# Expert results scattered with an add onto a stored residual, in place of a combine stage

**Profile.** One profiled execution on the slowest core, in us unless ns is written; L12 is line 12 of the kernel. 1 busy time (PEld: TensorE's weight loads), 2 busy tenths in 40 slices (PEclk: granted clock), 3 DMA queues, 4 the chain that ended last, 5 costly groups with the idle time before them and its releaser, 6 DMA issues. The chain is left out here.

```text
span 1101.8 us, 21880 instructions
## 1 busy us (share of the span) xinstructions
PE 924.1 (84%) x5698; PEld 561.1 (51%) x5698; DVE 870.8 (79%) x1963; ACT 564.4 (51%) x1085; POOL 739.0 (67%) x526
## 2 busy tenths in 40 slices
PE   4665598999999999999999998743999999999900
PEld 2433033344344443444344434333999999999800
DVE  7998667798878887888779886444989898899734
ACT  5333165666666666676666666511333333333334
POOL 4777056669888888889888988861555555555534
PEclk9989599999999999999999999956999999999955
DMA  3656433213332342224332320015777777777479
GB/s 115 186 158 185 118 85 96 68 40 107 103 86 66 94 112 79 72 82 115 88 89 63 106 82 12 17 60 170 214 218 219 218 218 218 217 218 217 140 201 263
DMA packets 111557, 143.72 MB, mean 130 GB/s; under 512 B 18208, under 2 KB 83616, under 8 KB 111520
## 3 DMA queue, kind: packets, MB, share of 16 engines
q1 hardware_dynamic: 102816, 125.31, 40.4%
q0 software_dynamic: 8704, 17.97, 4.7%
HBM read 107.02 MB, written 35.93 MB: 130 GB/s over the span
## 5 line engine op out<-in xcount | busy, mean ns | idle before, releaser
L688 POOL TENSOR_TENSOR weights<-weights,adj_T 128x1024 f32<-128x1024 f32 x128 | 318.2, 2506 | 102.4 <-ACT weights L771 100.7
L771 ACT ACTIVATE weights<-psum 128x512 f32<-128x512 f32 x512 | 287.6, 595 | 172.9 <-PE psum L1034 162.9
L943 DVE TENSOR_REDUCE minus_max<-psum 128x2 f32<-128x1024 f32 x256 | 305.5, 1212 | 19.2 <-PE psum L1047 18.6
L1201 POOL DMA_INDIRECT outs_by_choice<-block_out,row_of_result x144 | 158.1, 1098 | 141.4 <-issue 68.0
L1034 PE MATMUL psum<-q_stack,k_stack 98*128 98x512 bf16 x512 | 177.6, 390 | 17.0 <-ACT weights L771 15.3
L1047 PE MATMUL psum<-k_stack,q_stack 96*128 96x512 bf16 x512 | 160.7, 397 | 24.7 <-ACT four_ident L760 13.6
L1306 PE MATMUL psum<-block_T_parts,w_parts 128*128 128x256 f32 x1296 | 176.0, 291 | 2.9 <-DVE block_T_parts L1228 2.9
L1306 PEld LDWEIGHTS psum<-block_T_parts,w_parts 128*128 128x128 f32 x1296 | 161.0, 193 | 11.8 <-DVE block_T_parts L1228 6.5
L697 POOL DMA_INDIRECT rows_by_expert<-xn,row_index x128 | 127.5, 996 | 36.0 <-issue 34.9
L1032 PE MATMUL psum<-log_adj_T,four_ident 128*128 128x512 f32 x384 | 139.7, 475 | 0.5 <-ACT weights L771 0.2
L999 PE MATMUL psum<-weights,v_pad 128*32 128x512 f32 x1024 | 137.3, 608 | 1.9 <-POOL weights L688 1.9
(11 more groups left out here) (139 smaller groups left out, 1179.5 us busy)
## 6 DMA issues: line engine op xcount, KB each, us to landing
w_block<-w SPq DMA_DIRECT2D x72, 384.0 KB, 3.3
adj_T<-adjT SPq DMA_DIRECT2D x16, 1024.0 KB, 6.1
w_block<-w SPq DMA_DIRECT2D x72, 192.0 KB, 2.6
qk_parts_dram<-qk_parts SPq DMA_DIRECT2D x16, 768.0 KB, 4.1
q_stack<-qk_parts_dram SPq DMA_DIRECT2D x192, 64.0 KB, 2.2
k_stack<-qk_parts_dram SPq DMA_DIRECT2D x192, 64.0 KB, 2.2
block_rows<-rows_by_expert SPq DMA_DIRECT2D x72, 130.0 KB
results_of_choices<-outs_by_choice SPq DMA_DIRECT2D x32, 256.0 KB, 4.0
```

What stands on the lines that cost most here:

```text
L688: pool.tensor_tensor(ex[:, s % RING, :, :], ex[:, s % RING, :, :], adj[:, u, s % HALF // 2, :].unsqueeze(1).to_broadcast([P, 2, NODES]), A ...
L771: act.activation(ex[:, s % RING, h, :], ST[h], ACT.Exp, scale=DH ** -0.5).then_inc(exp_ready, 1)
L943: dve.tensor_reduce(mx[:, 2 * (1 - u) + g, col:col + 2], SM[s % 2], AX.X, ALU.max, negate=True).then_inc(max_done, 1)
L1201: pool.indirect_dma_start(outs_d[:, :], bass.IndirectOffsetOnAxis(ap=dest[:, q, t:t + 1], axis=0), yr[:, q, t, :], None).then_inc(y_out[q] ...
```

**Starting point.**

| | us |
|---|---|
| median of 3 executions | 1108.74 (1105.43 to 1109.52) |
| the profiled execution, its own time | 1103.97 |
| its span in the profile | 1101.8 |
| TensorE busy in the span | 924.1 (84%) |
| VectorE, GpSimd, ScalarE busy | 870.8 (79%), 739.0 (67%), 564.4 (51%) |
| one expert block to the next: starts of the first product on TensorE (1035.35, 1039.24) | 3.89 |
| DMA engines busy, 0 to 675 us (projections and attention) | 34% |
| DMA engines busy, 690 to 1020 us (mostly experts) | 63% |
| TensorE busy, 1035 to 1102 us | 9.6 of 67 |
| GpSimd: 144 scatters of results | 158.1, mean 1.10 each |

**Reference program.**

```python
x = x + gnn(layernorm(x), adj)       # attention with log(adj + 1e-6) as a bias
h = layernorm(x)
probs = softmax(h @ router_w.T)      # [8192, 8]
topk_probs, topk_idx = top_k(probs, 2)
gates = topk_probs / (sum(topk_probs) + 1e-9)
y_e = (silu(h @ w1[e].T) * (h @ w3[e].T)) @ w2[e].T
x = x + sum over the two chosen e of gates_e * y_e
```

**Modification.** The list of rows grows from 130 to 132 words: each row now carries its token number as an integer and both gates (the first, and the difference of the second from the first). SyncE stores each graph's residual into the output during attention. In the expert stage VectorE picks each row's gate, ScalarE multiplies by it as it copies the result out of PSUM, in two instructions of 128 columns in place of one of 256, and GpSimd scatters the gated rows with an add in the DMA, straight into the output. The rows of one expert are different tokens, so blocks of one expert may be in flight together; at a block that starts another expert the earlier blocks must have landed. That is kept in a table of semaphore values, three for each block, made by VectorE in the table step; GpSimd loads the three values into registers for each block and waits on them. Four blocks of rows behind the output, which empty rows add into, are stored first. The combine stage is gone.

```diff
-FIRST, TOKEN = HID, HID + 1
-WIDE = HID + 2
+FIRST, TOKEN, GATE = HID, HID + 1, HID + 2
+WIDE = HID + 4
+U32 = mybir.dt.uint32
+BACK = 3
...
+        fresh, need = self.fresh, self.need
+        L(dve.tensor_tensor(fresh[:, 1:NB], m.number[0:1, 1:NB], m.number[0:1, 0:NB - 1], ALU.not_equal))
+        L(dve.tensor_scalar(fresh[:, 1:NB], fresh[:, 1:NB], float(16 * SUB), None, ALU.mult))
+        L(dve.tensor_tensor(need[:, :, 1:NB], m.blocks[0:1, NB:].rearrange("p (k n) -> p k n", n=NB)[:, :, 1:NB],
+                            fresh[:, 1:NB].unsqueeze(1).to_broadcast([1, BACK, NB - 1]), ALU.add))
+        dve.tensor_scalar(m.wait_i[:, :, 1:NB], need[:, :, 1:NB], float(16 * SUB), None, ALU.max
+                          ).then_inc(self.tab_ready, 1)
...
-        sp.wait_ge(self.tab_ready, 1)
+        for q in range(DEEP):
+            sp.dma_start(self.out_d[TOKENS + q * BLOCK:TOKENS + (q + 1) * BLOCK, :].rearrange(
+                             "(p s) c -> p s c", s=SUB), self.empty[:, :, 0:HID]).then_inc(self.ends, 16)
+        sp.wait_ge(self.tab_ready, 2)
         for q in range(EARLY):
             w13_in(sp, self.m, self.w13_d, expert(sp, self.m, q), q)
-        sp.wait_ge(self.ends, 16 * (EXPERTS + 1))
-        sp.wait_ge(self.tab_ready, 2)
-
-
-def stage_attention(nc, m, adj_d, qk_d, rows_d, w13_d, w2_d):
+        sp.wait_ge(self.ends, 16 * (EXPERTS + 1 + DEEP))
+        sp.wait_ge(self.tab_ready, 3)
...
+                    if tail:
+
+                        wait_alone(sp, m, x1_ready, b)
+                        sp.dma_start(out_d[bass.ds((b - 1) * NODES, NODES), :].rearrange(
+                                         "(t p) c -> p t c", p=P),
+                                     m.x[:, bass.ds((b - 1) * TILES, TILES), :]).then_inc(x1_stored, 16)
...
+                        dve.tensor_tensor(top[:, :, 1], top[:, :, 1], top[:, :, 0], ALU.subtract)
                         dve.scalar_tensor_tensor(tsum[:, 1, :], psum_all[:, :], 1e-9, tsum[:, 0, :],
...
-                        dve.tensor_tensor(m.gates[:, bass.ds(c * TILES, TILES), :], top[:, :, 0:TOP],
+                        dve.tensor_tensor(xn[:, cu, :, GATE:GATE + TOP], top[:, :, 0:TOP],
...
                 def step(j, r, q):
-
-                    if q >= 2:
-                        wait_alone(pool, m, y_out[q - 2], 16 * SUB * (r + 1))
-                    else:
-                        wait_alone(pool, m, y_out[q + 2], 16 * SUB * r)
+                    for back in range(1, BACK + 1):
+                        if not isinstance(j, int) or j >= back:
+                            before = pool.value_load(m.wait_i[0:1, back - 1, bass.ds(j, 1)], min_val=16 * SUB,
+                                                     max_val=16 * SUB * (NB // DEEP))
+                            wait_alone(pool, m, y_out[(q - back) % DEEP], before)
                     wait_alone(pool, m, y_ready, j + 1 + 1)
-                    wait_alone(pool, m, dest_ready, j + 1)
                     for t in range(SUB):
                         pool.indirect_dma_start(
-                            outs_d[:, :], bass.IndirectOffsetOnAxis(ap=dest[:, q, t:t + 1], axis=0),
-                            yr[:, q, t, :], None).then_inc(y_out[q], 16)
-                every_block(step)(pool)
+                            out_d[:, :], bass.IndirectOffsetOnAxis(
+                                ap=dest[:, q, t:t + 1], axis=0),
+                            yr[:, q, t, :], None, compute_op=ALU.add).then_inc(y_out[q], 16)
+                for q in range(DEEP):
+                    step(q, 0, q)
+                with pool.Fori(1, NB // DEEP) as i:
+                    for q in range(DEEP):
+                        step(DEEP * i + q, i, q)
...
-                    dve.tensor_scalar(second[:, q, :], xr[:, q, :, FIRST], m.number[:, bass.ds(j, 1)],
-                                      float(TOKENS), ALU.not_equal, ALU.mult).then_inc(off_ready, 1)
-                    dve.wait_ge(off_ready, j + 1)
-                    if q % 2:
-
-                        dve.tensor_scalar(odd_empty[:, q, :], xr[:, q, :, FIRST], 0.0, float(BLOCK),
-                                          ALU.is_lt, ALU.mult)
-                        dve.tensor_tensor(second[:, q, :], second[:, q, :], xr[:, q, :, TOKEN], ALU.add
-                                          ).then_inc(token_ready, 1)
-                        wait_pos(dve, token_ready, 2 * r + q // 2 + 1)
-                        dve.tensor_tensor(dest[:, q, :], second[:, q, :], odd_empty[:, q, :],
-                                          ALU.add).then_inc(dest_ready, 1)
+                    if q:
+                        dve.tensor_scalar(odd_empty[:, q % 2, :], xr[:, q, :, FIRST], 0.0, -float(q),
+                                          ALU.min, ALU.mult).then_inc(picked, 1)
                     else:
-                        dve.tensor_tensor(dest[:, q, :], second[:, q, :], xr[:, q, :, TOKEN],
-                                          ALU.add).then_inc(dest_ready, 1)
+                        dve.sem_inc(picked, 1)
+                    dve.scalar_tensor_tensor(as_second[:, q % 2, :], xr[:, q, :, FIRST],
+                                             m.number[:, bass.ds(j, 1)], xr[:, q, :, GATE + 1],
+                                             ALU.not_equal, ALU.mult).then_inc(picked, 1)
+                    dve.wait_ge(picked, 2 * j + 2)
+                    if q:
+                        dve.tensor_tensor(dest[:, q, :], odd_empty[:, q % 2, :],
+                                          xr[:, q, :, TOKEN].bitcast(U32), ALU.add)
+                    else:
+                        dve.tensor_copy(dest[:, q, :], xr[:, q, :, TOKEN].bitcast(U32))
+                    dve.tensor_tensor(gate[:, q, :], as_second[:, q % 2, :], xr[:, q, :, GATE],
+                                      ALU.add).then_inc(gate_ready, 1)
                     dve.wait_ge(act_ready, j + 1 + 2)
                     wait_pos(dve, y_psum, j - 1)
...
-                        act.copy(yr[:, (q - 1) % DEEP, :, :],
-                                 Y[:, 0:SUB * HID].rearrange("p (s c) -> p s c", s=SUB)
-                                 ).then_inc(y_ready, 1)
+                        act.wait_ge(gate_ready, j)
+                        for t in range(SUB):
+                            last = act.activation(yr[:, (q - 1) % DEEP, t, :], Y[:, t * P:(t + 1) * P],
+                                                  ACT.Copy, scale=gate[:, (q - 1) % DEEP, t:t + 1])
+                        last.then_inc(y_ready, 1)
...
-def stage_combine(nc, m, outs_d, out_d):
-
-    with ExitStack() as ctx:
...
-        outs = nc.dram_tensor("outs_by_choice", [TOP * TOKENS + 2 * BLOCK, HID], F32).ap()
         stage_projections(nc, m, x, (wq, wk, wv, wo, bo, router, before, small, blocks), qk, adjT)
-        stage_attention(nc, m, adjT, qk, rows, w13, w2)
-        stage_experts(nc, m, w13, w2, rows, outs)
-        stage_combine(nc, m, outs, out)
+        stage_attention(nc, m, adjT, qk, rows, w13, w2, out)
+        stage_experts(nc, m, w13, w2, rows, out)
...
+    numbers = np.arange(N_BLOCKS)
+    done = [16 * SUB * np.maximum((numbers - back) // DEEP, 0) for back in range(1, BACK + 1)]
+    blocks = np.concatenate([numbers] + done).astype(np.float32)
```

More of the change, by code:

```diff
@@ L137, in place @@
     m.small = sb("small_constants", [P, 2 * EXPERTS + TILES])
-    m.blocks = sb("block_numbers", [P, N_BLOCKS])
-    m.gates = sb("gates", [P, GRAPHS * TILES, TOP])
+    m.blocks = sb("block_numbers", [P, (1 + BACK) * N_BLOCKS])
     m.seen = sb("seen_before", [P, 2, EXPERTS])
@@ L147, in place @@
     m.src_i = sb("read_row", [1, N_BLOCKS], mybir.dt.uint32)
+    m.wait_i = sb("stored_before", [1, BACK, N_BLOCKS], mybir.dt.uint32)
     m.w13_loaded = [sem(f"w13_loaded{q}") for q in range(DEEP)]
@@ L428, with __init__ @@
 class Tables:
-    def __init__(self, nc, ctx, m, rows_d, w13_d, w2_d, ex):
+    def __init__(self, nc, ctx, m, rows_d, w13_d, w2_d, out_d, ex):
         def sb(name, shape, dt=F32):
@@ L436, in __init__ @@
         E, NB, I32 = EXPERTS, N_BLOCKS, mybir.dt.int32
-        self.m, self.rows_d, self.w13_d, self.w2_d = m, rows_d, w13_d, w2_d
+        self.m, self.rows_d, self.w13_d, self.w2_d, self.out_d = m, rows_d, w13_d, w2_d, out_d
         self.empty = sb("empty_rows", [P, SUB, WIDE])
@@ L449, in __init__ @@
         self.src_f = sb("read_row_f", [1, NB])
+        self.fresh, self.need = sb("starts_expert", [1, NB]), sb("stored_before_f", [1, BACK, NB])
         self.end_i = sb("end_row", [1, E], mybir.dt.uint32)
@@ L458, in empty_rows @@
         pool.memset(empty[:, :, 0:FIRST], 0.0)
-        pool.memset(empty[:, :, FIRST:TOKEN], -1.0)
-        pool.tensor_scalar(empty[:, :, TOKEN], m.small[:, 2 * EXPERTS:2 * EXPERTS + SUB],
+        pool.memset(empty[:, :, FIRST:TOKEN], -float(BLOCK))
+        pool.memset(empty[:, :, GATE:WIDE], 0.0)
+        pool.tensor_scalar(empty[:, :, TOKEN].bitcast(U32), m.small[:, 2 * EXPERTS:2 * EXPERTS + SUB],
```

(72 more changed lines are left out.)

**Estimate beforehand.** TensorE was taken to set the expert stage's pace, 3.89 us a block, with the combine stage as pure tail. Removing 48 us of tail and adding 3 us of stores gave -45 us, so 1063 us, range 1053 to 1090 us.

**Effect.** Slower: a run takes 4.0% more time than it did.

The changed kernel takes 1155.39 us (median of 4 executions, 1143.59 to 1157.11) against 1107.09 us: a ratio of 1.0398, with an interval of 1.0357 to 1.0439. It is about 4% slower. The profiled execution took 1154.05 us, with a span of 1152.3 us.

A forecast was written before the change was run, and what follows sets the result against it.

The forecast's parts named there:

- The tail: End of the kernel: the combine stage, 48 us, goes; the interval from the last scatter's issue to 1053.67 us stays.
- The price of a scatter: Expert stage, GpSimd: a block's two scatters counted as 2.5 us, within TensorE's pace of 3.89 us a block.
- The waits at expert changes: Expert stage: waiting for a landing delays GpSimd by some 2 us, which four output buffers absorb.
- The register loads: Expert stage, GpSimd: three per block, 0.5 to 0.7 us each, pass under running scatters with little cost.
- The rival forecast: Expert stage: loads add to scatters, 5.4 us a block, 1.5 over TensorE's pace, about 1165 us; chance of slower 0.12.
- The additional stores and the table: Ahead of the first expert weights: four more stores add about 2 to 3 us on the path.
- Attention: Attention stage: the residual stores should hide, the DMA engines being a third busy; no cost counted.

**Why the prediction was wrong.**

The forecast was 1063 us, 45 us faster; the kernel became about 48 us slower. The main cause has two parts, each measured by itself. In the expert stage the scatter with an add takes GpSimd at least 1.55 us instead of 0.96. That leaves GpSimd no slack to make good the times at which it has to wait for earlier scatters to land: the stage takes 54 us more from the first to the last expert product, some 40 us of it with the waits at expert changes (blocks at which another expert begins) and the other 14 us, by the trace and the code, with waits at the stage's first blocks. In attention one additional VectorE operation shifts a larger one by 0.07 us, and in some graphs that one then waits for GpSimd: 35 us more. Against these 89 us stand 38 us that the kernel gained at its end. With the subtraction moved behind VectorE's larger operation and the rows written instead of added, the kernel took 1070.4 us; with the subtraction moved, the add kept and no waits at expert changes, 1078.6 us.

- **The tail.** Predicted: 48 us of combine stage go, and the interval between the last scatter and what follows it stays. The mechanism was right and its size was off: that interval stayed (4.8 us before, 5.2 us after), but the time from the start of the last expert product to the end fell by only 38.2 us. GpSimd had fallen four blocks behind, and eight scatters at 1.86 us from start to start stood behind that start.

- **The price of a scatter: a mis-sized term.** The prediction took 2.5 us for a block's two scatters, from the rows of the plain scatter, and did not reckon with the add changing the instruction. Measured: 1.55 us undisturbed and 0.30 us between them, so 3.7 us for two at the least, and 3.99 us a block on average where GpSimd did not wait, against TensorE's 3.89 us from block to block. With the add taken away and all waits and register loads left in place, the expert products took 286.0 us from first to last instead of 333.4.

- **The waits at expert changes: the step that failed.** The prediction said that such a wait delays GpSimd by 2 us and that four output buffers absorb it. Seven of these pauses lasted 5.2 to 6.2 us and an eighth 4.0 us: in the one followed through the trace, the landing came 4.50 us after the last scatter's start, then two register loads that stand behind the wait, then the next scatter. Buffers absorb a pause only if the engine can catch up before the next one. At 3.99 us a block GpSimd gained nothing on TensorE in the 8 or 9 blocks of an expert, so each pause stayed. With plain scatters it took 3.2 to 3.6 us a block while it was behind and had caught up after some five blocks; there TensorE's wait for the second product's input was 3.8 us in all instead of 29.8. With the add kept and no waits at expert changes, the products took 293.5 and 294.4 us from first to last, 14 to 15 us above the 279.5 us of before; with the waits and no add, 6.5 us above it; with both, 54 us.

- **The waits of the first blocks: left out.** The prediction speaks of expert changes alone. The code makes blocks 1 to 4 wait for the block before them too, and GpSimd paused there for 16.4 us in all. With the add and without waits at expert changes these pauses are still there, and TensorE's pauses ahead of blocks 8 to 11 then make up 13 of the 14 to 15 us that the stage is longer. That the one causes the other is read from the trace and the code; no run took these waits out alone.

- **The register loads: right, for the pace that counts.** The prediction expected them to pass under running scatters, at little cost, though at 0.5 to 0.7 us each. A load took 0.29 us and its whole sequence, with bounds and wait, 0.7 us. With the loads kept and plain scatters the expert stage was nearly back to its old pace. They were not wholly hidden: with plain scatters a block's first scatter started 0.75 us after the end of its third sequence, up to 1.3 us behind the end of the scatter before it, and GpSimd, when behind, took 3.2 to 3.6 us a block instead of the 2.5 us of two scatters, still inside the 3.89 us. At the expert change followed through the trace, two of the three stand behind the landing and are part of the pause. The rival forecast, that the loads add to the scatters and the kernel takes about 1165 us, came near the measured 1155.4 us by luck: with the loads kept, the plain scatters and the moved subtraction gave 1070.4 us.

- **The additional stores and the table: right in size, and off the path.** The four stores took 2.67 us of SyncE's queue, and the time from the end of attention to the first expert product did not change (20.3 and 20.1 us).

- **Attention: a step that was left out.** The prediction looked at the residual stores and at DMA, and weighed VectorE's additional operations only in the expert stage. In the router's third step the change adds a subtraction of 128 x 4 elements. It moves VectorE's 1.22 us product from 0.25 to 0.27 us to 0.32 to 0.33 us behind the start of a GpSimd scatter, and then that product takes up to 6.43 us, as it ends only after GpSimd's next two. The kernel before with that subtraction alone, its result unread, took 1201.1 us, 8% more. The changed kernel with the subtraction moved behind the product took 1125.2 us instead of 1155.4. The residual stores and the wider rows are in that kernel too, and its attention is within 7.3 us of the old one; in the run with the subtraction moved and no waits at expert changes it is within 0.3 us. How many products are lost is not fixed by the code of attention: three, five and ten of 6.4 us in the traces of three kernels that share it, so the 35 us could as well have been less or more.

- **The rule behind it.** The Trainium skill, in "SBUF — State Buffer", section "Who interferes with whom", says that a VectorE instruction with two inputs in SBUF contends with a GpSimd instruction that reads SBUF, and that the second to issue blocks fully until the first is over. The trace agrees that the loser blocks fully: VectorE's product has two such inputs and took 6.43 us, through both of GpSimd's products. The starts in the trace do not show that the first to start wins: VectorE's product started 0.65 us ahead of GpSimd's product and lost, and 0.33 us behind the start of GpSimd's running scatter, which did not hold it up at 0.27 us. In the eight traces together 93 such products started while a scatter ran. All 62 that started up to 0.328 us behind the scatter's start ran in 1.2 us, and 30 of the 31 that started at 0.329 to 0.342 us were lost. GpSimd's product follows the scatter's start by 0.98 us in these cases, so the same could be said of the distance to that product. Why that instant decides is not shown.

- **What forces the wait.** The Trainium skill, in "DMA: Bandwidth & Descriptors", section "Rules for kernel authors", says that an accumulating DMA reads its destination and writes it later, so that an earlier access of the same bytes has to be waited for. No run here adds to shared rows without that wait, so nothing here shows what would be lost.

**What to carry to other kernels.**

When an operation moves into a DMA that another engine issues, price the issuing instruction anew, and compare it with the time per step: an engine whose own work fills the pace (3.99 us a block here, against 3.89) turns each rare wait into a lasting delay. Before adding even a tiny VectorE operation, look in the trace at what stands behind it on VectorE and what GpSimd does at that moment: a shift of under 0.1 us can decide which of the two waits for the other. Then time the addition by itself in the old kernel, since that separates such a shift from the change proper.

**What the runs showed of the hardware.**

- GpSimd's indirect scatter of 128 rows of 512 bytes took it 0.96 us (undisturbed, median) when it wrote and 1.55 us when it added.
- A three-part sequence on GpSimd's queue (register load, bounds, wait) took 0.7 us and ran while a scatter was being worked on. Three of them a block made GpSimd's own pace 3.2 to 3.6 us a block with plain scatters, where two scatters alone take 2.5 us.
- A VectorE operation of 0.14 us, with an effect of 0.07 us on what follows it, cost 93 us over a kernel of 1108 us, by deciding which of two engines waits in twelve graphs.
- VectorE's product with two SBUF inputs, started during a GpSimd scatter that GpSimd products follow, ran undisturbed in all 62 cases up to 0.328 us behind the scatter's start and waited for two whole GpSimd products in 30 of 31 cases from 0.329 us on.
